# Masked linear attention: moving the product of V and the weights behind the scores, and its copy to the head of ScalarE's step

## The diff under test

On TensorE the product of V and the weights of tile i-5 goes from the end of the step to right behind the scores, with an explicit wait for the copy of tile i-6 out of psX. On ScalarE the copy of that product goes from the end of the step to its head, and xhat from second place to the end. All operations and their number are the same.

```diff
@@ -824,6 +824,19 @@
                                            wide[32 * g:32 * g + 32, s, b].rearrange("p j n -> p (j n)"),
                                            start=True, stop=True, skip_group_check=True)
                     mm.then_inc(s_done, 1)
+                for u, s in at(i, r, 5):
+                    wait(pe, pv_kept, u)
+                    if u >= NT - 3:
+                        wait(pe, v_kept, u + 1)
+                    for j in range(4):
+                        for g in range(4):
+                            for b in range(B2):
+                                mm = pe.matmul(psX[32 * g:32 * g + 32, b, 0:S],
+                                               Vj[S * b:S * b + S, s, P * j + 32 * g:P * j + 32 * g + 32],
+                                               W[S * b:S * b + S, s, 4 * g + j, :],
+                                               start=j == 0, stop=j == 3, skip_group_check=True,
+                                               tile_position=(S * b, 32 * g))
+                    mm.then_inc(pv_done, 1)
                 for u, s in at(i, r, 2):
                     wait(pe, qk_kept, u)
                 for u, s in at(i, r, 1):
@@ -850,18 +863,6 @@
                               skip_group_check=True)
                     pe.matmul(psTQK[:, Q:Q + P], w["q"][:, 0, :], xT[:, s, :], start=False, stop=True,
                               skip_group_check=True).then_inc(qk_done, 1)
-                for u, s in at(i, r, 5):
-                    if u >= NT - 3:
-                        wait(pe, v_kept, u + 1)
-                    for j in range(4):
-                        for g in range(4):
-                            for b in range(B2):
-                                mm = pe.matmul(psX[32 * g:32 * g + 32, b, 0:S],
-                                               Vj[S * b:S * b + S, s, P * j + 32 * g:P * j + 32 * g + 32],
-                                               W[S * b:S * b + S, s, 4 * g + j, :],
-                                               start=j == 0, stop=j == 3, skip_group_check=True,
-                                               tile_position=(S * b, 32 * g))
-                    mm.then_inc(pv_done, 1)
             run_steps(pe, NT, DEPTH, RING, step)
 
         @block.scalar
@@ -869,15 +870,15 @@
             scales.scalar(act)
 
             def step(i, r):
+                for u, s in at(i, r, 5):
+                    wait(act, pv_done, u + 1)
+                    wait(act, y_done, u - 1)
+                    act.activation(X[:, s % 2, :].rearrange("p (b n) -> p b n", b=B2), psX[:, :, 0:S], ACT.Copy
+                                   ).then_inc(pv_kept, 1)
                 for u, s in at(i, r, 1):
                     wait(act, xT_done, u + 1)
                     wait(act, qk_done, u - 3)
                     act.activation(xT[:, s, :], psTQK[:, 0:P], ACT.Copy).then_inc(xT_kept, 1)
-                for u, s in at(i, r, 0):
-                    wait(act, xT_done, u - 3)
-                    scales.ready(act, u)
-                    act.activation(xhat[:, s, :], c.x[:, u, :], ACT.Identity, bias=c.nmr[:, bass.ds(u, 1)],
-                                   scale=c.rstd[:, bass.ds(u, 1)]).then_inc(xhat_made, 1)
                 for u, s in at(i, r, 2):
                     wait(act, qk_done, u + 1)
                     wait(act, s_done, u - 3)
@@ -885,11 +886,11 @@
                     scales.ready(act, u, True)
                     act.activation(flat[:, s, :], psTQK[:, Q:Q + P], ACT.Identity, scale=scale, bias=q_bias)
                     act.activation(still[:, s, :], psTQK[:, K:K + P], ACT.Identity, bias=k_bias).then_inc(qk_kept, 1)
-                for u, s in at(i, r, 5):
-                    wait(act, pv_done, u + 1)
-                    wait(act, y_done, u - 1)
-                    act.activation(X[:, s % 2, :].rearrange("p (b n) -> p b n", b=B2), psX[:, :, 0:S], ACT.Copy
-                                   ).then_inc(pv_kept, 1)
+                for u, s in at(i, r, 0):
+                    wait(act, xT_done, u - 3)
+                    scales.ready(act, u)
+                    act.activation(xhat[:, s, :], c.x[:, u, :], ACT.Identity, bias=c.nmr[:, bass.ds(u, 1)],
+                                   scale=c.rstd[:, bass.ds(u, 1)]).then_inc(xhat_made, 1)
             run_steps(act, NT, DEPTH, RING, step)
 
         @block.vector
```

## What the kernel has to compute

```
def _L2_xattn_ref(query, key, value, mask, Wq, bq, Wk, bk, Wv, bv, Wo, bo):
    q = _split_heads(query @ Wq.T + bq)       # 16 heads of 8
    k = _split_heads(key @ Wk.T + bk)
    v = _split_heads(value @ Wv.T + bv)
    scores = jnp.einsum('bhqd,bhkd->bhqk', q, k) / np.sqrt(DH)
    scores = jnp.where(mask == 0, jnp.float32(EPS), scores)
    out = jnp.einsum('bhqk,bhkd->bqhd', scores, v).reshape(B, S, E)
    return out @ Wo.T + bo
x = x + _L2_xattn_ref(_layernorm(x), ctx_1024, ctx_1024, mask_Bx1xSxS2_ik1, ...)
```

## Baseline

| | |
|---|---|
| time, median of 3 | 2100.71 us |
| profiled execution, its own time | 2107.64 us |
| its span | 2105.9 us |
| PE, PEld busy | 88%, 69% |
| VectorE, ScalarE, GpSimd busy | 77%, 63%, 54% |
| the stage: first and last copy_predicated (64) start at | 1071.3 and 1246.3 us |

### Its profile

One profiled execution on the slowest core, in us unless ns is written; L12 is line 12 of the kernel. 1 busy time (PEld: TensorE's weight loads), 2 busy tenths in 40 slices (PEclk: granted clock), 3 DMA queues, 4 the chain that ended last, 5 costly groups with the idle time before them and its releaser, 6 DMA issues. The chain is left out here.

```text
span 2105.9 us, 79155 instructions
## 1 busy us (share of the span) xinstructions
PE 1851.7 (88%) x31023; PEld 1461.0 (69%) x31023; DVE 1629.8 (77%) x3786; ACT 1328.7 (63%) x3796; POOL 1131.4 (54%) x1424
## 2 busy tenths in 40 slices
PE   5999977979999979999989985999886763899998
PEld 4777755757888858888767763877665542677776
DVE  6888877867777778888856666776555997699998
ACT  4777775656666656666545553555444773599997
POOL 6777744875555435555568855635554243233332
PEclk9999987999999989999999997999998776699999
DMA  5222212002121165000011110135552520000000
GB/s 127 53 53 54 52 35 60 1 20 76 63 84 54 39 103 10 1 1 1 1 34 40 39 34 21 43 129 168 194 193 80 155 81 19 2 19 19 19 19 24
DMA packets 185351, 116.68 MB, mean 55 GB/s; under 512 B 82556, under 2 KB 177432, under 8 KB 181272
## 3 DMA queue, kind: packets, MB, share of 16 engines
q1 hardware_dynamic: 173656, 74.27, 14.8%
q0 software_dynamic: 8064, 35.97, 4.9%
q10 hardware_dynamic: 3264, 1.38, 0.3%
HBM read 83.28 MB, written 28.27 MB: 53 GB/s over the span
## 5 line engine op out<-in xcount | busy, mean ns | idle before, releaser
L1555 POOL TENSOR_TENSOR L1f_hl<-L1f_h,L1f_hh 128x512 fp32r<-128x512 f32 x128 | 167.3, 1308 | 125.6 <-DVE L1f_hh L1567 125.6
L1514 ACT ACTIVATE L1f_h<-L1f_H,L1f_w_b 128x512 f32<-128x512 f32 x192 | 132.5, 690 | 100.9 <-PE L1f_H L967 96.0
L409 POOL TENSOR_TENSOR L3f_wide<-L3f_flat,head_of_row 128x512 f32<-128x512 f32 x64 | 66.7, 1043 | 189.3 <-PE L3f_S L498 166.8
L1940 DVE TENSOR_TENSOR L2f_both_h<-L2f_both_G,L2f_both_act 128x512 f32<-128x512 f32 x114 | 78.7, 690 | 101.6 <-ACT L2f_both_act L1915 82.0
L1567 DVE CAST L1f_hh<-L1f_h 128x512 fp32r<-128x512 f32 x192 | 125.2, 659 | 34.1 <-ACT L1f_h L1514 31.9
L1915 ACT ACTIVATE L2f_both_act<-L2f_both_A 128x512 f32<-128x512 f32 x114 | 68.2, 598 | 130.1 <-PE L2f_both_G L967 92.4
L1832 POOL DMA_INDIRECT token_y<-L1f_w_w,L2f_both_token x88 | 89.4, 1016 | 81.8 <-DVE L1f_w_w L1959 60.2
L409 POOL TENSOR_TENSOR L1a_wide<-L1a_flat,head_of_row 128x512 f32<-128x512 f32 x64 | 66.7, 1041 | 114.0 <-ACT L1a_flat L633 114.0
L657 DVE TENSOR_REDUCE L1a_mx<-L1a_S 128x16 f32<-128x1024 f32 x64 | 78.4, 1225 | 63.9 <-PE L1a_S L498 63.9
L657 DVE TENSOR_REDUCE L0a_mx<-L0a_S 128x16 f32<-128x1024 f32 x64 | 78.3, 1224 | 32.5 <-PE L0a_S L498 32.4
L905 DVE COPY_PREDICATED L2a_weights<-L2a_mask_raw,L2a_S 128x1024 f32<-128x1024 int32 x64 | 86.5, 1352 | 18.4 <-PE L2a_S L822 18.4
(11 more groups left out here) (560 smaller groups left out, 6872.7 us busy)
## 6 DMA issues: line engine op xcount, KB each, us to landing
L0a_mask_raw<-mask SPq DMA_DIRECT2D x256, 32.0 KB, 1.9
expert_split<-L1a_split_halves SPq DMA_DIRECT2D x7, 1152.0 KB, 5.1
L2f_both_xhat<-sorted_x SPq DMA_DIRECT2D x22, 258.0 KB
sorted_x<-L1f_zero SPq DMA_DIRECT2D x4, 1408.0 KB, 21.3
L0a_ctxT<-ctx_T SPq DMA_DIRECT2D x64, 64.0 KB, 1.9
L1a_ctxT<-ctx_T SPq DMA_DIRECT2D x64, 64.0 KB, 1.9
L1a_mask_raw<-mask SPq DMA_DIRECT2D x256, 0.1 KB
L2a_ctxT<-ctx_T SPq DMA_DIRECT2D x64, 64.0 KB, 2.4
```

The source lines that it names most:

```text
L409: pool.tensor_tensor(wide[:, s], flat[:, s, :].rearrange("p (b n) -> p b n", b=B2).unsqueeze(2).broadcast_to([P, B2, 4, S]), c.head_of_row ...
L1514: act.activation(h[:, q % 3, :], psH[:, q % 2, :], ACT.Relu, bias=b1[:, q:q + 1]).then_inc(h_kept, 1)
L1555: pool.tensor_tensor(hl[:, q % 3, :], h[:, q % 3, :], hh[:, q % 3, :], ALU.subtract).then_inc(hl_pool, 1)
L1940: dve.tensor_tensor(h[:, q, :], psG[:, z, :], act_sb[:, q, :], ALU.mult).then_inc(h_made, 1)
```

## Measured

The kernel needs nearly the same time, 0.2% more.

The changed kernel takes 2105.92 us in the median, the kernel before 2100.69 us in the same comparison: ratio 1.002, with a 95% interval of 1.001 to 1.0029. It is slower, by about 5 us. The profiled execution took 2105.84 us. That is 1.8 us less than the one of before, so the whole span of these two single executions doesn't show the loss; the stage itself does. The other way round went stages that the change doesn't touch: the third block's feed-forward part took 361.3 us in the one execution and 358.1 in the other, the fourth block's 319.1 and 315.4. The groups of line 906 (905 before) count the masked copies, from the start of the first to the start of the last.

What follows compares the result with a forecast made beforehand. The prediction took TensorE to bound the stage at 2.8 us a tile; filling 0.1 us of idle time in each of 64 tiles saves 6 us of about 2100, giving 2095 us, range 2084 to 2106.

Steps and rivals of the forecast that it cites:

- What bounds the stage: Whole stage of 64 tiles: TensorE sets the pace at 2.8 us a tile; VectorE and GpSimd do not.
- The drain: TensorE behind the scores: V's product fills 0.1 of 0.4 us per tile that the transpose's weight load idles; gains 6 us.
- ScalarE's ring of copies, xhat and transpose: K's product, Q and K copies, xhat, transpose: 2.55 us plus hand-overs, below 2.8, not binding; caps gain at 13 us.
- the new wait for the copy of the tile before: TensorE ahead of the product of V and the weights: the wait is long met, so no cost.
- The way to the other side: No idle time filled, late hand-overs around ScalarE's copies: 0.1 to 0.15 us per tile, about 2109 us; slower by over 0.3%: chance 0.15.

## Looking back

### Why the prediction was wrong

The main cause: the changed kernel is 5 us slower (2105.92 against 2100.69 us) because TensorE more often runs out of instructions in the middle of the product of V and the weights. Steps longer than the median by over 0.05 us cost 8.1 us in the changed kernel and 2.7 us before, in a stage of 180.1 against 175.0 us. With the product in half as many instructions of the same total length both orders take 173.2 us for the stage, with no long step at all.

The prediction was 2095 us, some 6 us faster than before; the kernel got 5 us slower. Point by point:

- **What bounds the stage.** It said that TensorE does, at about 2.8 us a tile (160 us over 57 tiles). Right in kind, but 2.8 was an average over two things: a steady step of 2.74 us, and a few disturbed ones (2.7 us in sum). Nobody had asked what disturbed them, and that was the part that the change moved.
- **The drain, the step that failed.** It held that 0.1 of the 0.4 us per tile for which the weight load behind the scores stands idle would be filled by other narrow products; 64 x 0.1 gave the whole forecast gain of 6 us. The gain was 0.00: the idle time came back at the same size ahead of the product (0.39 us per tile), and scores to scores is 2.74 us in both orders. Part of the reasoning was right: behind the product's 64 columns the transpose's load stands idle 0.09 us per tile instead of 0.40. But the product's own load took the 0.39 over, and that was put at nothing. The timeline from which the prediction read 0.74 us from scores to transpose was moreover one of the seven long steps; the median is 0.62. Each piece kept its length wherever it stood: 0.62 us for the scores, 0.79 for the product, 0.69 from the transpose to K, 0.64 for K and Q.
- **ScalarE's ring of copies, xhat and transpose.** It said 2.55 us, below the step, and so not binding. Right: the median step didn't grow. Right too was that the new wait for the copy of the tile before is long met: that copy starts at 1144.76 us and lasts 0.28 us, and the next product starts at 1146.61. With TensorE's order changed and ScalarE's left as it was, the step is 3.08 us and the kernel takes 1.0088 times as long, since the product then waits for its buffer.
- **The way to the other side.** For a slower kernel it named late hand-overs in that ring, at 0.1 to 0.15 us per tile. The sign came true and the mechanism did not: the median step has no new wait in it.
- **What was missing.** The supply of instructions, which the sum left at nothing; it is what turned a gain of zero into a loss of 5 us. The stage has 178 weight loads and matmuls a tile, of which 128 are the product, issued in 0.8 us. TensorE gets them in blocks of 16 KB, about 255 of its instructions each. After a stop TensorE went on 1.2 to 1.55 us after the landing of a block, and the transfer took 0.9 to 1.6 us. The shortest time in which 256 instructions were used up was 3.1 us, with two bursts in it, so little is left over. In the changed order a block whose boundary lies 38 to 61 instructions into the product got its refill under way 0.9 to 1.7 us behind the boundary; in the order before, at the same place, 0.4 to 1.0 us. Those blocks lasted 3.6 to 4.2 us in the changed order and 3.1 to 3.7 us before. Over the whole stage 32 of 44 blocks were needed within 1.56 us of their landing in the changed order, 16 of 44 before, and none with the product in half as many instructions, where every block landed at least 2.4 us before it was needed.

Shown: that the stalls end 1.2 to 1.55 us behind the landing of refills, at multiples of 256 instructions, and that they vanish, with the whole difference between the two orders in the stage, when there are fewer instructions. Shown too that the loads of context and mask aren't needed for it: without them the long steps still cost 6.8 us. Only observed: that refills start later in the new order, also with ScalarE's order left as it was. Why they do is open. The places of TensorE's semaphore waits relative to the burst are a candidate, and no run tested it. Issuing the loads later gave 11.4 us of long steps in the one profiled execution of the new order and 2.5 us in that of the old one; the times (ratios to before of 1.0023 and 1.0009) don't show that it made the new order any slower than it was.

### What to carry to other kernels

Where a fully unrolled stage keeps TensorE busy with many tiny products, look at the distribution of step lengths, not at their mean: a steady step with a few long ones, and idle time in the midst of a run of equal matmuls, point to instructions that come late. The releaser "issue" alone doesn't say so, since the steady 0.39 us behind the scores has it too; stops at multiples of 256 instructions that all end at about the same distance behind the landing of a packet of instructions (1.2 to 1.55 us here) do. Reordering such a stage can't be costed by durations and waits alone; count weight loads and matmuls per microsecond, and first try the same work in fewer, wider instructions. And where two engines share a single buffer, look at the order of both: here TensorE's half of the change alone cost 0.9%, and ScalarE's half alone deadlocks.

### What the runs showed of the hardware

- TensorE stopped for up to 1.04 us (from start to start) inside the product's run of matmuls without a semaphore in sight. It goes on 1.2 to 1.55 us after a 16 KB transfer of instructions has landed; the gaps of 0.2 us or more in the order before, in the changed order and in the changed order without loads all do.
- A block was never used earlier than 1.21 us after its packet had landed, in any of the eight kernels traced. The packet starts about when the block before it is entered (from 0.7 us before that boundary to 2.8 us behind it), so the supply is about one block ahead.
- One such transfer per about 255 weight loads and matmuls: 40 packets for 10278 of them before, 39 for 9931 in the changed kernel, 26 for 6611 with fewer instructions.
- The idle time of about 0.39 us behind the scores was the same before the full-width load of the transpose and before loads of 64 rows by 32 columns. It did depend on what stood ahead: the transpose's load stood idle 0.40 us per tile behind the scores (256 columns), 0.31 us behind products of 192 columns and 0.09 us behind those of 64.
- A product of 64 instruction pairs over 64 columns and one of 32 pairs over 192 columns take the same time to the next operation, 0.79 and 0.81 us.
